# Expert weights loaded from ScalarE's queue at the start and split by ScalarE and VectorE in a hybrid attention and mixture-of-experts kernel

## The chip, the cores and the metric

The kernel runs on one core of a Trainium2 chip, in one launch. The metric is device time in microseconds (us) of that core, from many engines at once: TensorE (PE in the profile, its weight loads PEld), VectorE (DVE), ScalarE (ACT), GpSimd (POOL) and SyncE (SP), which issues most of the transfers. Engines meet only at semaphores. TensorE's clock has two levels here, 1.2 and 2.4 GHz; the profile gives the granted share of the higher one.

## The reference

The input x is 32 images of 16 x 16 positions and 96 channels. Three residual blocks follow one another:

```
x = x + window_attention(group_norm(x))     # 8x8 windows, 12 heads of 8, softmax
t = x as 256 tokens per image
t = t + delta_attention(layer_norm(t))      # per image: features of k and v, an 8x8 matrix per head,
                                            # a Gaussian mask, lambda from four small vectors
t = t + experts(layer_norm(t))              # 4 experts, top 2 by a softmax gate, 96 -> 384 -> 96, exact gelu
```

All is float32. The weights of the experts are ew1 (4 x 96 x 384) and ew2 (4 x 384 x 96).

## The kernel before

The work has two phases. In the first, 16 blocks of two images (512 tokens) go through the two attentions; in the second, 16 tiles of 512 tokens go through the experts. The change touches the opening of the program and the first phase; the second phase reads what it prepares.

**The expert weights.** A float32 product in the second phase is made of float32r parts: the rounded weight and the remainder that the rounding leaves. For the up projection three tiles are packed so that one matmul of 128 rows carries several partial products: `up_a`, `up_b` (128 x 4 x 384 each, 1536 columns) and `up_c` (128 x 3 x 128, 384 columns). For the down projection `down_parts[0]` is the rounded weight and `down_parts[1]` the remainder (128 x 4 x 3 x 96, 1152 columns each). The raw weights are loaded into staging places `stage_a`, `stage_b`, `stage_c` and `down_w`, which lie in the far end of `t2_all`, still unused then (lines 129 to 133). Four large loads (0.19 to 0.58 MB) and twelve small ones (32 rows x 128 columns, into `stage_c`) count up `experts_loaded` (lines 524 to 531). GpSimd then writes the rounded parts, five copies, in iteration 0 (`first_weight_parts`, lines 726 to 736) and the remainders, three subtractions, in iteration 1 (`second_weight_parts`, lines 738 to 748), each in its own place of GpSimd's list (lines 703 to 716). VectorE's `residual2` waits for the remainders, because it writes into `t2_all` (line 1479).

**The first phase.** Every engine walks the same list of 17 iterations (`schedule`, line 436), each with its own hand-written order of steps. Iteration number b = 2k + u works at once on five blocks: it normalises block b + 2 (`norm`: transposes of x, group statistics, projections of q and k and their split into three bfloat16 parts), packs and projects v for b + 1 (`project`), runs the window attention of b in four pairs of windows (`attend`), finishes the window attention of b - 1 and starts the delta attention of it (`tail_a`), and finishes that of b - 2 (`tail_b`). So iteration 0 has neither tail, iteration 1 has `tail_a`, and from iteration 2 on both are there. Iterations 2 to 13 are a hardware loop; the others are written out.

One pair of windows passes through `scores_of` on TensorE (line 824), `maxima` and `max_parts` on VectorE, `max_transpose` on TensorE, `pack_max` on ScalarE (line 1210), `shifted_scores` on TensorE (line 844), `exp_probs` on ScalarE (line 1216) and `pv` on TensorE (line 859). ScalarE's list for an iteration is at lines 1281 to 1307, VectorE's at 1582 to 1612, TensorE's at 1006 to 1052. `keep_busy` (line 982) issues matmuls of 512 columns whose result nobody reads; where there is no `tail_b` each of iterations 0 and 1 has eight of them.

**The transfers.** SP issues nearly all of them, one after another, and waits in its list where data isn't there yet: `pack` (line 469) stores the parts of q and k of a block to DRAM and loads them back in the layout of the heads, `fetch` (line 509) loads x of a block for the normalisation into one of two buffers, `fetch_residual` (line 515) the same x for the residual. The list begins at line 495: x of blocks 0 and 1, nine small weights, pack(0,0), x of block 2 (`fetch(1, 0)`), the residual of block 0, pack(0,1), the sixteen expert loads, x of block 3 (`fetch(1, 1)`), the residual of block 1, two bias columns, then the loop. ScalarE's queue issues only the q, k, v weights of the window attention with their bias and four lambda vectors (`load_setup`, line 1169).

**The opening.** Before the list of iterations each engine has a hand-written one: TensorE at lines 1055 to 1092, ScalarE at 1309 to 1330, VectorE at 1626 to 1667, GpSimd at 607 to 773. It normalises blocks 0 and 1 and works out constants: the key rows (`pad_keys`, `clear_keys`), the mask `attn_mask` from `gauss` and a column `lam_col`, and the gate weights folded into the projection. `lam_col` comes from the lambda vectors in a chain over VectorE (`lam_prod`, `lam_sum`), ScalarE (`lam_exp`), VectorE (`lam_dif`, `lam_keep`) and TensorE (line 1078) back to VectorE (line 1661); TensorE goes on to the transposes at line 1081 only when it has been copied. `consts_ready` counts GpSimd's constants, the last of them at line 768.

## Time and profile before

| what | us |
|---|---|
| median of 3 runs | 664.08 |
| lowest, highest | 658.3, 666.32 |
| profiled execution, its time | 664.83 |
| profiled execution, its span | 662.8 |
| PE busy in it | 603.0 (91%) |
| DVE busy | 515.0 (78%) |
| ACT busy | 501.1 (76%) |
| POOL busy | 121.6 (18%) |

The span runs from the first to the last instruction; the time of the execution holds what lies around it too. Times in rows are counted from the span's start. Busy shares are means over the whole span, so they say little about one stage. In rows of a timeline the columns are start, duration from the first to the last of the merged instructions, engine, line, operation, what it writes <- reads, shapes, how many; in brackets how long the engine stood idle before it and what ended that. SPq and ACTq rows are issues of transfers.

### The profile page before, as it was taken

What the parts mean: (1) busy time and instruction counts of PE and PEld (TensorE: products, weight loads), DVE (VectorE), ACT (ScalarE), POOL (GpSimd) and SP (SyncE); (2) the same over time, 40 slices, a digit from 0 to 9 for tenths busy, and PEclk for the clock granted to TensorE, in tenths of its full rate; (3) what the DMA queues carried; (4) which work ended last, traced back from release to release, by engine and by line L of the source; (5) the groups of instructions that cost most, each with busy time, mean ns of one, the idle gap of its engine ahead of it and who ended that gap; (6) DMA issues with size and microseconds to landing.
All of it is one profiled execution on the core that took longest, in us unless ns stands there. A gap on an engine that the chain in (4) does not pass through costs nothing.

```text
span 662.8 us, 19935 instructions
## 1 busy us (share of the span) xinstructions
PE 603.0 (91%) x6864; PEld 426.0 (64%) x6864; DVE 515.0 (78%) x1346; ACT 501.1 (76%) x871; POOL 121.6 (18%) x292
## 2 busy tenths in 40 slices
PE   5777999999999999999989879899999999999995
PEld 2355667767777766777656556566666666666663
DVE  4756488888888888888755866988888888888885
ACT  2354578788778787778846278798989898989983
POOL 5404421223321223321222413000000000000000
PEclk9687599999999999999979988999999999999998
DMA  1885646644545644545500330344434444444431
GB/s 47 214 179 125 167 102 158 167 132 117 141 125 150 166 133 116 136 124 144 155 14 3 71 101 16 81 100 96 95 95 95 95 95 100 97 95 95 106 76 24
DMA packets 65534, 72.09 MB, mean 109 GB/s; under 512 B 36250, under 2 KB 56284, under 8 KB 63964
## 3 DMA queue, kind: packets, MB, share of 16 engines
q1 hardware_dynamic: 65290, 71.53, 43.7%
q8 instruction: 20, 0.33, 0.2%
q10 hardware_dynamic: 210, 0.11, 0.1%
q14 instruction: 14, 0.11, 0.1%
HBM read 40.02 MB, written 22.15 MB: 94 GB/s over the span
## 4 chain that ended last, share of the span: by engine, by line
PE 58%; DVE 22%; issue 7%; ACT 5%; SPq 3%; POOL 2%; POOLq 1%; DVEq 1%; DMA 1%; ACTq 0%
PE ps L979 7%; PE ps L980 6%; PE ps L956 6%; PE ps L958 5%; PE ps L957 5%; PE ps L918 4%; SPq L454 3%; PE ps L971 3%; PE ps L809 3%; PE ps L986 2%; PE ps L833 2%; PE ps L944 2%; DVE hidden_part L1703 2%; DVE neg_max L1411 2%; DVE h L1499 2%
## 5 line engine op out<-in xcount | busy, mean ns | idle before, releaser
L1703 DVE TENSOR_TENSOR hidden_part<-hidden,hidden_part 128x512 fp32r<-128x512 f32 x192 | 128.7, 689 | 43.4 <-ACT hidden_part L1342 35.2
L1341 ACT ACTIVATE hidden<-ps,up_bias 128x512 f32<-128x512 f32 x192 | 132.2, 689 | 30.6 <-PE ps L980 30.5
L1342 ACT ACTIVATE hidden_part<-ps,up_bias 128x512 fp32r<-128x512 f32 x192 | 130.9, 682 | 0.0
L979 PE MATMUL ps<-in_a,up_a 128*128 128x512 f32 x192 | 83.5, 435 | 0.0
L956 PE MATMUL ps<-hidden_part,down_part 128*96 128x512 f32 x192 | 76.6, 399 | 1.8 <-DVE hidden_part L1703 1.6
L980 PE MATMUL ps<-in_b,up_b 128*128 128x512 f32 x192 | 76.3, 397 | 0.0
L958 PE MATMUL ps<-hidden_part,down_part 128*96 128x512 f32 x192 | 76.1, 396 | 0.0
L957 PE MATMUL ps<-hidden_part,down_part 128*96 128x512 f32 x192 | 75.4, 393 | 0.0
L1411 DVE TENSOR_REDUCE neg_max<-ps 128x12 f32<-128x768 f32 x64 | 61.0, 953 | 13.4 <-PE ps L833 11.7
L1221 ACT ACTIVATE probs<-ps 128x768 f32<-128x768 f32 x64 | 51.4, 804 | 24.2 <-PE ps L854 24.1
L1213 ACT ACTIVATE q_packed<-ps 24x768 bf16<-24x768 bf16 x64 | 51.3, 802 | 14.2 <-PE ps L842 12.1
L979 PEld LDWEIGHTS ps<-in_a,up_a 128*128 128x128 f32 x192 | 36.5, 190 | 20.7 <-issue 11.9
L871 PEld LDWEIGHTS ps<-probs,v_heads 128*32 128x32 f32 x1536 | 33.1, 115 | 20.0 <-issue 14.3
L871 PE MATMUL ps<-probs,v_heads 128*32 128x64 f32 x1536 | 40.7, 230 | 3.4 <-ACT probs L1221 1.6
L640 POOL TENSOR_TENSOR gn_rstd<-gn_var,minus_half 96x2 f32<-96x2 f32 x16 | 11.2, 702 | 164.5 <-DVE gn_var L1391 164.5
L956 PEld LDWEIGHTS ps<-hidden_part,down_part 128*96 128x96 f32 x192 | 31.1, 162 | 15.5 <-issue 4.4
L980 PEld LDWEIGHTS ps<-in_b,up_b 128*128 128x128 f32 x192 | 36.6, 191 | 5.6
L958 PEld LDWEIGHTS ps<-hidden_part,down_part 128*96 128x96 f32 x192 | 31.0, 162 | 13.5
L957 PEld LDWEIGHTS ps<-hidden_part,down_part 128*96 128x96 f32 x192 | 31.1, 162 | 12.2
L833 PE MATMUL ps<-k_split,q_packed 96*64 96x128 bf16 x768 | 34.6, 227 | 3.9 <-DVE neg_max L1411 3.9
L1397 DVE TENSOR_TENSOR rest_room<-ps,parts_room 96x512 f32<-96x512 f32 x32 | 21.8, 683 | 20.7 <-ACT parts_room L1194 20.6
L854 PE MATMUL ps<-q_packed,k_split 120*64 120x64 bf16 x1536 | 37.7, 201 | 0.1
(194 smaller groups left out, 1186.4 us busy)
## 6 DMA issues: line engine op xcount, KB each, us to landing
mix_rows<-mix_dram SPq DMA_DIRECT2D x16, 768.0 KB, 5.4
parts_dram<-parts_room SPq DMA_DIRECT2D x32, 288.0 KB, 2.7
q_packed<-parts_dram SPq DMA_DIRECT2D x16, 576.0 KB, 4.5
k_split<-parts_dram SPq DMA_DIRECT2D x32, 288.0 KB, 5.6
parts_dram<-parts_room SPq DMA_DIRECT2D x32, 192.0 KB, 2.5
in_c<-in_a SPq DMA_DIRECT2D x64, 64.0 KB, 4.4
x_in<-in_x SPq DMA_DIRECT2D x64, 48.0 KB, 4.0
parts_dram<-parts_room SPq DMA_DIRECT2D x32, 96.0 KB, 2.4
```

Of the source, the lines that this page charges most:

```text
L871: last = pe.matmul(o_ps[g * VW:(g + 1) * VW, r * NIT + at:r * NIT + at + T], v_heads[u][:, w, hp, :], probs[p % 2][:, hp, w2 * T:(w2 + 1) ...
L956: pe.matmul(out, w_parts[0], x_parts[0], start=start, stop=False)
L957: pe.matmul(out, w_parts[1], x_parts[0], start=False, stop=False)
L958: return pe.matmul(out, w_parts[0], x_parts[1], start=False, stop=stop)
L979: pe.matmul(up_bank(u, n), up_a[:, e, cols], in_a[u][:, :], start=False, stop=False)
L980: pe.matmul(up_bank(u, n), up_b[:, e, cols], in_b[u][:, :], start=False, stop=True).then_inc(up_ready, 1)
L1213: act.activation(q_packed[u][KROWS:KROWS + MROWS, :, p * TP:(p + 1) * TP], max_ps.unsqueeze(1).broadcast_to([MROWS, HP, TP]), ACT.Copy).th ...
L1221: act.activation(probs[p % 2][:, :, :].rearrange("p (b h) t -> p b (h t)", b=2), pT_ps, ACT.Exp, scale=SCALE).then_inc(probs_ready, 1)
L1341: act.activation(hidden[n % 4][:, :], up_bank(u, n), ACT.Gelu, bias=bias).then_inc(hidden_ready, 1)
L1342: act.activation(hidden_parts[n % 4][0][:, :], up_bank(u, n), ACT.Gelu, bias=bias)\
L1411: dve.tensor_reduce(neg_max[:, :].rearrange("p (b h) -> p b h", b=2), s_ps, AX.X, ALU.max, negate=True)\
L1703: dve.tensor_tensor(hidden_parts[n % 4][1][:, :], hidden[n % 4][:, :], hidden_parts[n % 4][0][:, :].bitcast(F32), ALU.subtract).then_inc(h ...
```

## The change

- Of the sixteen expert loads, the four large ones are issued from ScalarE's queue, right behind the q, k, v weights and the lambda vectors; the twelve small ones from SP ahead of pack(0,0). SP's `fetch(1, 1)` moves up, directly behind `fetch(1, 0)`.
- GpSimd's eight weight operations go. ScalarE makes the five rounded copies in iteration 0 at four places of its list (`weight_rounding`), VectorE the three remainders in iteration 1 (`weight_remainder`). `residual2` loses its wait.
- In the opening, the lambda chain and the mask's exponential come earlier on VectorE, ScalarE and TensorE, `clear_keys(1)` goes ahead of block 0's statistics, `pad_keys(0)` and block 1's remainders behind the mask, and TensorE's filling matmuls are placed anew (3, 6 and 6 become 3 and 8).

The diff, without the removed functions of GpSimd (they stand above, lines 726 to 748):

```diff
@@ -504,6 +504,9 @@
             load(bproj1[C:C + 1, 0:C], bp1.rearrange("(a n) -> a n", a=1), weights_loaded)
+            for n in range(NE * CH):
+                e, c, r = n // CH, n % CH, n % 4
+                load(stage_c[r * REST:(r + 1) * REST, n // 4, :], ew1[e, 64:C, c * 128:(c + 1) * 128], experts_loaded)
             pack(0, 0)
...
@@ -519,17 +522,9 @@
             fetch(1, 0)
+            fetch(1, 1)
             fetch_residual(0, 0)
             pack(0, 1)
-            load(stage_a[0:C, :, :], ew1.rearrange("e c n -> c e n"), experts_loaded)
-            load(stage_a[C:128, :, :], ew1[:, 64:C, :].rearrange("e c n -> c e n"), experts_loaded)
-            load(stage_b[64:128, :, :], ew1[:, 0:64, :].rearrange("e c n -> c e n"), experts_loaded)
-            load(down_w[:, :, :, :].rearrange("p e c n -> p (e c) n"),
-                 ew2.rearrange("e (c p) n -> p (e c) n", p=128), experts_loaded)
-            for n in range(NE * CH):
-                e, c, r = n // CH, n % CH, n % 4
-                load(stage_c[r * REST:(r + 1) * REST, n // 4, :], ew1[e, 64:C, c * 128:(c + 1) * 128], experts_loaded)
-            fetch(1, 1)
             fetch_residual(0, 1)
...
@@ -702,10 +697,6 @@
                     gn_rstd_of(*after(k, u, 2))
-                if is_block(k, u, 0):
-                    first_weight_parts()
-                if is_block(k, u, 1):
-                    second_weight_parts()
                 if is_block(k, u, 1):
...
@@ -722,30 +713,6 @@
                 pool.wait_ge(zeros_set, u + 2)
-
...
 
...
@@ -1070,20 +1037,19 @@
             v_proj(0, 0, 1)
-            q_proj(0, 1)
-            keep_busy(TAIL_B, 3)
-            k_proj(0, 1)
-            keep_busy(TAIL_B, 6)
             pe.wait_ge(lam_keep_ready, 1)
             pe.matmul(lam_ps, head_rows[:, :], lam_keep[:, :], start=True, stop=True).then_inc(lam_col_ready, 1)
+            keep_busy(TAIL_B, 3)
+            q_proj(0, 1)
+            k_proj(0, 1)
             pe.wait_ge(weights_loaded, 16 * 9)
...
             pe.wait_ge(v_copied, 2)
-            keep_busy(TAIL_B, 6)
-            pe.wait_ge(k_rest, 2)
+            keep_busy(TAIL_B, 8)
+            pe.wait_ge(k_rest, 1)
             pe.wait_ge(wq1T_copied, 2)
...
@@ -1172,6 +1138,12 @@
                     act.dma_start(lam_in[:, n, :], a).then_inc(lam_loaded, 16)
+                for dst, src in ((stage_a[0:C, :, :], ew1.rearrange("e c n -> c e n")),
+                                 (stage_a[C:128, :, :], ew1[:, 64:C, :].rearrange("e c n -> c e n")),
+                                 (stage_b[64:128, :, :], ew1[:, 0:64, :].rearrange("e c n -> c e n")),
+                                 (down_w[:, :, :, :].rearrange("p e c n -> p (e c) n"),
+                                  ew2.rearrange("e (c p) n -> p (e c) n", p=128))):
+                    act.dma_start(dst, src).then_inc(experts_loaded, 16)
 
...
@@ -1264,6 +1236,19 @@
 
+            def weight_rounding(n):
+
+                if n == 0:
+                    act.wait_ge(experts_loaded, 16 * EXPERT_LOADS)
+                    act.activation(down_parts[0][:, :, :, :], down_w, ACT.Copy).then_inc(weight_part1, 1)
+                    act.activation(up_c[:, :, :], stage_c, ACT.Copy).then_inc(weight_part1, 1)
+                elif n == 1:
+                    act.activation(up_b[64:128, :, :], stage_b[64:128, :, :], ACT.Copy).then_inc(weight_part1, 1)
+                elif n == 2:
+                    act.activation(up_b[0:64, :, :], stage_a[0:64, :, :], ACT.Copy).then_inc(weight_part1, 1)
+                else:
+                    act.activation(up_a[:, :, :], stage_a, ACT.Copy).then_inc(weight_part1, 1)
+
             def exp_gate():
...
@@ -1273,6 +1258,7 @@
                 drained = tail_a and not attend
+                splitting = is_block(k, u, 0)
 
...
@@ -1285,6 +1271,7 @@
                 when(project, copy_v, *j, 1)
+                when(splitting, weight_rounding, 0)
                 when(attend, pack_max, k, u, 0)
...
@@ -1295,22 +1282,29 @@
                 when(attend, exp_probs, k, u, 1)
+                when(splitting, weight_rounding, 1)
                 when(tail_a, copy_oT, *a)
...
                 when(norm, first_part, *n, 0)
+                when(splitting, weight_rounding, 2)
                 when(attend, pack_max, k, u, 3)
...
                 when(tail_a, copy_h1T, *a)
+                when(splitting, weight_rounding, 3)
 
...
             copy_xT(0, 0)
+            act.wait_ge(lam_sums, 1)
+            act.activation(lam_exp[:, :], lam_sum[:, :], ACT.Exp).then_inc(lam_exps, 1)
             act.wait_ge(consts_ready, 2)
...
             copy_xT(0, 1)
+            act.wait_ge(offs_sq_ready, 1)
+            act.activation(gauss[:, :], offsets_sq[:, :], ACT.Exp, scale=-2.0).then_inc(gauss_ready, 1)
             first_part(0, 0, 0)
...
@@ -1319,12 +1313,8 @@
             copy_v(0, 0, 1)
-            act.wait_ge(lam_sums, 1)
-            act.activation(lam_exp[:, :], lam_sum[:, :], ACT.Exp).then_inc(lam_exps, 1)
             first_part(0, 1, 0)
             first_part(0, 1, 1)
-            act.wait_ge(offs_sq_ready, 1)
-            act.activation(gauss[:, :], offsets_sq[:, :], ACT.Exp, scale=-2.0).then_inc(gauss_ready, 1)
             act.wait_ge(wq1T_ready, 1)
...
@@ -1476,7 +1466,6 @@
                 pair = (2 * k + u) * NP
-                dve.wait_ge(weight_part2, 3)
                 dve.wait_ge(y1_ready, nth(k, u))
...
@@ -1525,6 +1514,21 @@
 
+            def weight_remainder(n):
+
+                if n == 0:
+                    dve.wait_ge(weight_part1, 1)
+                    dve.tensor_tensor(down_parts[1][:, :, :, :], down_w, down_parts[0][:, :, :, :].bitcast(F32),
+                                      ALU.subtract).then_inc(weight_part2, 1)
+                elif n == 1:
+                    dve.wait_ge(weight_part1, 2)
+                    dve.tensor_tensor(up_c[:, :, :], stage_c, up_c[:, :, :].bitcast(F32),
+                                      ALU.subtract).then_inc(weight_part2, 1)
+                else:
+                    dve.wait_ge(weight_part1, 5)
+                    dve.tensor_tensor(up_b[64:128, :, :], stage_b[64:128, :, :], up_b[64:128, :, :].bitcast(F32),
+                                      ALU.subtract).then_inc(weight_part2, 1)
+
             def gate_shift(group):
...
@@ -1574,6 +1578,7 @@
                 drained = tail_a and not attend
+                splitting = is_block(k, u, 1)
 
...
@@ -1597,14 +1602,17 @@
                 when(norm, gn_var_of, *n)
+                when(tail_b, copy_fold, *b)
                 when(is_block(k, u, 0), place_gate)
-                when(tail_b, copy_fold, *b)
+                when(splitting, weight_remainder, 0)
                 when(drained, gate_compare, 0)
...
                 when(tail_b, residual2, *b)
+                when(splitting, weight_remainder, 1)
                 when(tail_a, residual1, *a)
...
                 when(tail_b, norm2, *b)
+                when(splitting, weight_remainder, 2)
                 when(norm, rest_of, *n, 0)
...
@@ -1631,32 +1639,29 @@
             last.then_inc(wqk0_ready, 1)
+            clear_keys(1)
             gn_stats_of(0, 0)
...
             gn_var_of(0, 0)
+            dve.wait_ge(lam_loaded, 16 * 4)
+            dve.tensor_tensor(lam_prod[:, :, :], lam_in[:, 0:4:2, :], lam_in[:, 1:4:2, :], ALU.mult)\
+                .then_inc(setup_step, 1)
             dve.tensor_copy(offsets_f[:, :], offsets[:, :]).then_inc(setup_step, 1)
+            dve.wait_ge(setup_step, 2)
+            dve.tensor_reduce(lam_sum[:, :], lam_prod[:, :, :], AX.X, ALU.add).then_inc(lam_sums, 1)
+            dve.tensor_tensor(offsets_sq[:, :], offsets_f[:, :], offsets_f[:, :], ALU.mult).then_inc(offs_sq_ready, 1)
             gn_stats_of(0, 1)
             gn_spread_of(0, 1)
+            dve.wait_ge(lam_exps, 1)
+            dve.tensor_tensor(lam_dif[:, :], lam_exp[:, 1:2], lam_exp[:, 0:1], ALU.subtract).then_inc(setup_step, 1)
+            dve.wait_ge(setup_step, 3)
+            dve.tensor_scalar(lam_keep[:, :], lam_dif[:, :], 1.0 - LAMBDA_INIT, None, ALU.add)\
+                .then_inc(lam_keep_ready, 1)
             rest_of(0, 0, 0)
...
             third_part(0, 0, 1)
-            dve.wait_ge(lam_loaded, 16 * 4)
-            dve.tensor_tensor(lam_prod[:, :, :], lam_in[:, 0:4:2, :], lam_in[:, 1:4:2, :], ALU.mult)\
-                .then_inc(setup_step, 1)
-            dve.wait_ge(setup_step, 2)
-            dve.tensor_reduce(lam_sum[:, :], lam_prod[:, :, :], AX.X, ALU.add).then_inc(lam_sums, 1)
-            dve.tensor_tensor(offsets_sq[:, :], offsets_f[:, :], offsets_f[:, :], ALU.mult).then_inc(offs_sq_ready, 1)
-            pad_keys(0)
-            rest_of(0, 1, 0)
-            rest_of(0, 1, 1)
-            dve.wait_ge(lam_exps, 1)
-            dve.tensor_tensor(lam_dif[:, :], lam_exp[:, 1:2], lam_exp[:, 0:1], ALU.subtract).then_inc(setup_step, 1)
-            dve.wait_ge(setup_step, 3)
-            dve.tensor_scalar(lam_keep[:, :], lam_dif[:, :], 1.0 - LAMBDA_INIT, None, ALU.add)\
-                .then_inc(lam_keep_ready, 1)
-            clear_keys(1)
             dve.wait_ge(lam_col_ready, 1)
...
@@ -1664,6 +1669,9 @@
             dve.wait_ge(setup_step, 4)
+            pad_keys(0)
+            rest_of(0, 1, 0)
+            rest_of(0, 1, 1)
             pad_keys(1)
...
```

## Rows read from the trace of the kernel before

**Rows 1.** Busy time by stage: stretch, length, busy by engine (instructions), PEclk, DMA share, GB/s.

```profile
50.60:58.10 7.50, 4.11 (x97) 2.87 (x91) 5.84 (x11) 3.79 (x8) 2.77 (x2) 0.92 0.36 76
58.10:81.00 22.90, 22.03 (x239) 14.97 (x241) 10.76 (x34) 11.52 (x18) 12.69 (x13) 0.51 0.65 157
81.00:101.10 20.10, 18.32 (x349) 14.26 (x348) 16.53 (x60) 15.61 (x29) 5.18 (x15) 1.00 0.50 126
```

**Rows 2.** Timeline of TensorE, opening to iteration 2.

```profile
29.65 0.37 PE L1081 MATMUL ps<-ident,wqkv 97*96 97x97 f32 x1 [2.64 <-DVE lam_col L1661]
...
32.54 0.38 PE L1089 MATMUL ps<-gate_w,wproj1T 96*97 96x4 f32 x2
...
33.46 0.53 PE L833 MATMUL ps<-k_split,q_packed 96*64 96x128 bf16 x12
...
36.88 0.61 PE L789 MATMUL ps<-ident,x_in 128*96 128x128 f32 x4 [0.16 <-ACT v_heads L1206]
...
85.10 0.64 PE L789 MATMUL ps<-ident,x_in 128*96 128x128 f32 x4 [0.20 <-ACT v_heads L1206]
```

**Rows 3.** Chain of waits, 0 to 110 us: start, length, what.

```profile
55.82 2.24 DMA x_in<-in_x
```

**Rows 4.** Line 454's issues, 0 to 60 us: ns least/median/most, first and last start.

```profile
L454 SPq DMA_DIRECT2D t_all<-in_L_ffn_w x16: 421/450/5752, 38.9 to 53.4; - x16
```

**Rows 5.** Timeline of SP's queue, opening.

```profile
9.08 0.25 SPq L454 DMA_DIRECT2D bproj<-in_L_attn_proj_b  x1
15.37 4.38 SPq L466 DMA_DIRECT2D parts_dram<-parts_room  x6
...
21.98 1.19 SPq L454 DMA_DIRECT2D k_split<-parts_dram  x2
```

**Rows 6.** DMA issues from 22.6, 23.25 and 53.8 us: KB each, median us to landing.

```profile
k_split<-parts_dram SPq DMA_DIRECT2D x1, 288.0 KB, 6.1
...
x_in<-in_x SPq DMA_DIRECT2D x4, 48.0 KB, 4.9
...
x_in<-in_x SPq DMA_DIRECT2D x4, 48.0 KB, 2.2
```

**Rows 7.** Timeline of VectorE, opening to iteration 1.

```profile
8.35 0.75 DVE L1370 BATCH_NORM_STATS2 gn_stats<-xT 96x6 f32<-96x256 f32 x2 [2.48 <-ACT xT L1179]
...
23.61 0.69 DVE L1397 TENSOR_TENSOR rest_room<-ps,parts_room 96x512 f32<-96x512 f32 x1
...
26.87 2.62 DVE L1616 MEMSET k_split<- 96x3072 f32 x1 [0.59 <-issue]
...
56.37 0.36 DVE L1430 TENSOR_TENSOR o_norm<-ps,o_rden 128x192 f32<-128x192 f32 x1
```

**Rows 8.** Timeline of ScalarE, opening to iteration 1.

```profile
4.20 1.28 ACT L1179 ACT_TABLE_LOAD   x1 [4.20 <-issue]
7.72 0.59 ACT L1179 ACTIVATE xT<-ps 96x512 f32<-96x512 f32 x1 [2.24 <-PE ps L789]
...
36.76 0.80 ACT L1213 ACTIVATE q_packed<-ps 24x768 bf16<-24x768 bf16 x1
...
43.36 0.80 ACT L1213 ACTIVATE q_packed<-ps 24x768 bf16<-24x768 bf16 x1 [0.40 <-PE ps L842]
...
47.35 0.59 ACT L1194 ACTIVATE parts_room<-ps 96x512 bf16<-96x512 f32 x1 [0.56 <-PE ps L804]
47.98 0.80 ACT L1213 ACTIVATE q_packed<-ps 24x768 bf16<-24x768 bf16 x1
49.85 0.59 ACT L1194 ACTIVATE parts_room<-ps 96x512 bf16<-96x512 f32 x1 [1.06 <-PE ps L809]
...
51.74 0.79 ACT L1221 ACTIVATE probs<-ps 128x768 f32<-128x768 f32 x1
...
54.85 0.66 ACT L1206 ACTIVATE v_heads<-ps 64x192 f32<-64x192 f32 x2 [0.85 <-PE ps L820]
```

**Rows 9.** Timeline of GpSimd, last constant counted by consts_ready.

```profile
24.46 0.27 POOL L768 MEMSET fold_w<- 1x208 f32 x1
```

More of the change, by code:

```diff
@@ L724, in clear_values @@
                 pool.wait_ge(zeros_set, u + 2)
-            def first_weight_parts():
-                pool.wait_ge(experts_loaded, 16 * EXPERT_LOADS)
-                pool.tensor_copy(up_a[:, :, :], stage_a).then_inc(weight_part1, 1)
-                pool.wait_ge(weight_part1, 1)
-                pool.tensor_copy(up_b[0:64, :, :], stage_a[0:64, :, :]).then_inc(weight_part1, 1)
-                pool.tensor_copy(up_b[64:128, :, :], stage_b[64:128, :, :]).then_inc(weight_part1, 1)
-                pool.wait_ge(weight_part1, 3)
-                pool.tensor_copy(up_c[:, :, :], stage_c).then_inc(weight_part1, 1)
-                pool.tensor_copy(down_parts[0][:, :, :, :], down_w).then_inc(weight_part1, 1)
-                pool.wait_ge(weight_part1, 5)
-            def second_weight_parts():
-                pool.wait_ge(gn_rstd_ready, 4)
-                pool.tensor_tensor(up_b[64:128, :, :], stage_b[64:128, :, :], up_b[64:128, :, :].bitcast(F32),
-                                   ALU.subtract).then_inc(weight_part2, 1)
-                pool.wait_ge(weight_part2, 1)
-                pool.tensor_tensor(up_c[:, :, :], stage_c, up_c[:, :, :].bitcast(F32),
-                                   ALU.subtract).then_inc(weight_part2, 1)
-                pool.tensor_tensor(down_parts[1][:, :, :, :], down_w, down_parts[0][:, :, :, :].bitcast(F32),
-                                   ALU.subtract).then_inc(weight_part2, 1)
-                pool.wait_ge(weight_part2, 3)
             pool.memset(bproj1[:, :], 0.0).then_inc(zeros_set, 1)
```

## The prediction

> **What bounds the kernel now.** I cut the trace into stages where the program turns from one iteration to the next, and read busy time and granted clock of each [rows 1]. Iteration 0 starts with the first scores at 33.46 [rows 2]. Iteration 1 takes 50.6 to 81.0, which is 30.4 us, although it has less to do than iteration 2, which takes 20.1: the second half of the delta attention has not begun in it. The reader is to see that from 58.1 to 81.0 TensorE is busy 22.03 of 22.90 us at a granted clock of 0.51, that is at 1.2 GHz, where iteration 2 has 1.00, 2.4 GHz. Next comes the chain of waits. Just before 58.1 it holds a transfer of x_in, 55.82 to 58.06 [rows 3], and ahead of that SP's own issuing: TensorE stood still for block 3's input, which SP issued behind the sixteen expert weight loads. One of these took 5752 ns to issue, the median 450 [rows 4]; their issues began from 38.9 to 53.4. So a wait, and then 23 us on the low clock.
>
> The other lost stretch lies before iteration 0. Its packed keys were issued at 21.98 and 22.58 [rows 5], and the second transfer took 6.1 us [rows 6], so they were there at 28.7; TensorE reached the first scores only at 33.46. In between it waited for lam_col, to 29.65 [rows 2]; VectorE had cleared the second key set, 2.62 us, ahead of that copy [rows 7].
>
> **The change, part by part.** Everything is priced by when iteration 2 starts, 81.0 now. What follows it is the same in both kernels.
>
> *Start of iteration 0.* The lambda steps leave the path, and clear_keys(1) goes into a gap of VectorE of 2.48 us ahead of 8.35 [rows 7]; by its own 2.62 it costs 0.1 there. Against that, ScalarE issues four large loads more before its first instruction. At 0.6 us each, as SP's two k_split [rows 5], its table load moves from 4.20 to 6.6 and ends at 7.9, where the first copy stood at 7.72 [rows 8]: 0.2 lost. Two small lambda operations and a wait stand ahead of block 0's first remainder on VectorE; two at the 0.36 of a 128x192 operation [rows 7] would be 0.7, I take 0.3. So the keys land near 29.3. On TensorE, consts_ready now comes last, from GpSimd at 24.7 [rows 9]; behind it stand eight keep_busy (512 columns each: 1.7 us at 2.4 GHz, 3.4 at 1.2) and the gate matmuls, 0.9 from 32.54 to 33.46 [rows 2], so 27.3 to 29.0. I take 29.4, 4.1 earlier. The ends are 4.8 (nothing lost, 28.7) and nothing.
>
> SP's part: twelve small loads (the REST rows) stand ahead of pack(0,0), whose first store is at 15.37; SP is free from 9.33 [rows 5]. Twelve times 0.45 [rows 4] is 5.4, hidden with 0.6 to spare. Behind pack(0,0), from about 23.9, block 3's four x_in issues go ahead of the residual's and of pack(0,1): twelve loads and six stores of 0.6 end at 34.7, and with 2 for the stores to land, 1.5 to issue and 6.1 for the keys block 1 is packed at 44.3. Iteration 0 took 17.1, so iteration 1 asks for it at 46.5 at the earliest: hidden. The bias loads follow and have no early reader. Block 3's input is there 20 us before its use. GpSimd loses its eight weight operations, and VectorE's residual2 a wait that had long been met.
>
> *Rounding on ScalarE, iteration 0.* The trace has no such copy. 768 columns take 0.80 and 512 take 0.59 [rows 8], so 0.82 ns a column and 0.17 fixed: 1.43 for 1536 columns, 1.11 for 1152, 0.49 for 384. Three of the first, one of each other: 5.9 us. By the slope alone it is 5.0, by 0.80/768 for every column 6.4; I take 5.9. ScalarE's order is fixed, so I replay it by the idle time ahead of each step [rows 8]. The first two copies put pack_max 0 back by 1.6. The next costs 1.43 less the 0.40 that pack_max 2 waits anyway: 2.6. first_part of q absorbs 0.56: 2.1. The third is in front of pack_max 3, which has no idle: 3.5. first_part of k absorbs 1.06, the last copy adds 1.43, and a small wait goes: about 3.7 late at the last exponentials of block 0, 51.74 now. Behind those wait pv, copy_v of block 2, v_proj, the second copy_v (ending 55.51 now) and then the transposes of block 3. They stood at 58.1 for the DMA, and 55.6 is what this chain alone gives; with 3.7 it is 59.3. From the first scores that is 25.8 against 24.6: **1.2 lost**. If the copies hid wholly, 2.5 would be gained; at 6.4 us of copying it is 1.7 lost.
>
> *The rest of iteration 1.* Now 58.1 to 81.0, 22.9 us. At the high clock the same way, from the transposes at 85.10 to the end of iteration 2 at 101.1, took 16.0 [rows 1, 2]. Iteration 1 has no second half of the delta attention, but VectorE gets the remainders: 512 columns take 0.69 and 192 take 0.36 [rows 7], so 1.03 ns a column, hence 1.35, 0.56 and 1.75, together 3.7. They stand where iteration 2 has residual2 and norm2, so I take its 16.0: **6.9 gained**. Wholly on the path the remainders would take back 3.7. The lower end is 13.7, as iteration 0 took from its transposes at 36.88 to 50.6 without either half; the upper end is 22.9, the low clock again.
>
> *Sum.* 4.1 - 1.2 + 6.9 = 9.8 us. The profiled execution took 664.83 (span 662.8 and 2.03 around it): **655.0 us**. The median of the three runs is 0.75 below it; I leave the forecast on the profiled one. All low ends together give 648.3.
>
> **Where a rule speaks against it.** Block 2's x_in took 4.9 us behind other bytes where block 3's took 2.2 [rows 6], so company costs a small transfer up to 2.7. The Trainium skill, "DMA: Bandwidth & Descriptors", section "Issuing engines are not separate DMA queues", says that DMAs from ScalarE and SP run on the same 16 DMA engines and interleave, so another queue saves issue time alone. The rows agree that bytes cost each other time. By it the 1.7 MB, moved into the opening, would hold up block 1's x_in by at most those 2.7, and the sum would be 657.7.
>
> **Rivals.**
> *R1, the clock falls anyway.* In iteration 0 TensorE waits longer than before at pack_max 0, 2 and 3 and then at the late exponentials; before, the clock fell after such a stand-still [rows 1]. If iteration 1 then runs low throughout, the 6.9 stays away: **661.9**. Against it: iteration 1 no longer has a wait for x_in. The Trainium skill, "TensorE: Matmul & The Clock Gate", section "What's actually happening", says that the low clock is the default and that activity lifts it; by that a low stretch with TensorE at work would be short and R1 near the forecast's 655.0. The row differs, 96% busy at 0.51 over 22.9 us, so R1 keeps its full price.
>
> *R2, slower: the clock is low in iteration 0 as well.* A microsecond at the low clock costs 6.9/22.9 = 0.30. On R1, 2.9 is left of the gain; it is gone when 10 of the 26 us from the first scores to block 3's transposes are low. With twice that, 20 us, it is 661.9 + 6 = **668**. For it: the four rounding copies thin out just this stretch. Against it: eight keep_busy stand right ahead of it, and each iteration keeps its eight.
>
> *R3, the queue fills.* If the 5.75 us issue [rows 4] comes again in the opening, where SP has 0.6 to spare, pack(0,0) starts 5.1 late and, its stores then back to back, iteration 0 some 4.4 late: **659.4**. Against it: the large loads are then in ScalarE's queue, with nothing behind them there.
>
> *R4, the copies hide.* Iteration 1 as short as 13.7 and the 1.2 gone: **651.5**.
>
> **Chances.** Forecast 0.42 (its own range 651 to 658), R1 0.24, R2 0.09, R3 0.11, R4 0.14. The range 649 to 665 takes in the low ends of the sum but for the last 0.7, and leaves out most of R2 and the best of R4. Two per cent is 13.3 us, about what a measurement of this kernel can tell from no change. Faster by more than that means under 650.8, half of R4 and a tenth of the forecast: 0.12 with rounding. Slower by more means over 677.4, the far end of R2: 0.03. Within: 0.85.
>
> **What would show it.** Right: the first scores near 29.4; block 3's transposes some 26 us later, released by ScalarE's copy_v; a granted clock near 1.00 in iteration 1; copies of 1.1 to 1.5 us; iteration 2 starting near 71. Wrong: a clock near 0.5 in iteration 1 (R1), or from the first scores on (R2); a long issue on SP or ScalarE before 15 us (R3); copies at twice the price; or block 1's x_in landing so late that block 0's chain slides.

## The result and the profile after

The changed kernel takes 658.86 us, the median of 20 runs (655.25 to 662.83), beside 663.59 for the kernel before in the same batches (20 runs, 658.3 to 666.32): the ratio is 0.9942, with a 95% interval from 0.992 to 0.9964. The gain is there, but it is a little under half of what was forecast: 4.7 us between the medians. The profiled execution took 660.0 (span 658.2), against 664.83: 4.8 less, where the sum of the forecast was 9.8.

The windows of the kernel after: first the stages as in [rows 1], which are iteration 0, iteration 1 up to block 3's transposes, the rest of iteration 1, iteration 2; then the same time cut where the clock changes. Columns: from:to, length, then busy us and count of PE, PEld, DVE, ACT, POOL, then the granted clock, the DMA engines' busy share, GB/s.

```profile
31.07:50.19 19.12, 15.05 (x273) 9.42 (x274) 8.42 (x28) 14.43 (x21) 0.89 (x2) 0.82 0.71 166
50.19:58.12 7.93, 5.66 (x99) 3.95 (x92) 4.05 (x7) 5.16 (x10) 0.00 (x0) 0.73 0.52 135
58.12:75.89 17.77, 15.46 (x239) 10.13 (x238) 13.22 (x40) 10.98 (x18) 5.03 (x6) 0.83 0.44 115
75.89:95.66 19.77, 18.35 (x347) 14.29 (x346) 16.78 (x61) 16.03 (x30) 5.18 (x15) 1.00 0.50 131
...
53.90:60.30 6.40, 6.27 (x86) 4.47 (x79) 3.12 (x10) 3.18 (x7) 0.00 (x0) 0.50 0.69 193
60.30:70.90 10.60, 8.46 (x174) 5.99 (x171) 9.76 (x29) 7.60 (x11) 4.57 (x5) 0.98 0.31 69
70.90:74.20 3.30, 3.30 (x8) 1.25 (x8) 1.74 (x5) 0.59 (x1) 0.46 (x2) 0.51 0.37 102
```

The 22.90 us at a clock of 0.51 [rows 1] have become 17.77 at 0.83. Two shorter stretches at 1.2 GHz are left in iteration 1, the first of them beginning ahead of block 3's transposes; iteration 0 has one as well, from 37.00 to 43.70. TensorE's timeline of the kernel after shows a stand-still ahead of each of the two:

```profile
27.31 3.21 PE L953 MATMUL ps<-ident_b 128*128 128x512 bf16 x8 [1.95 <-POOL fold_w L735]
...
31.07 0.53 PE L800 MATMUL ps<-k_split,q_packed 96*64 96x128 bf16 x12
...
53.52 0.79 PE L838 MATMUL ps<-probs,v_heads 128*32 128x64 f32 x24 [1.71 <-ACT probs L1193]
...
58.12 1.06 PE L756 MATMUL ps<-ident,x_in 128*96 128x128 f32 x4
...
70.77 1.89 PE L776 MATMUL ps<-xh,wqk 97*96 97x512 f32 x2 [1.54 <-DVE rest_room L1387]
```

The second line answers to the first scores at 33.46 [rows 2], the fourth to block 3's transposes at 58.1, which no longer wait for a transfer. So iteration 0 starts 2.4 us earlier, the way to the transposes takes 27.05 instead of 24.64 (2.4 lost), the rest of iteration 1 17.77 instead of 22.85 (5.1 gained). Iteration 2 starts at 75.89 instead of 80.95. What follows takes the same in sum (584.1 and 583.9 us of the profiled executions), though not in its parts. Up to the last transposes of x, which start at 298.51 instead of 304.91, the changed kernel wins another 1.3 us; from there to the end of the span it takes 359.7 instead of 357.9.

That last part is worth a look before the experiments. But for the wait of `residual2` no edit in this document touches the work in it, and yet it takes 354.7 to 359.9 us in the profiled executions of the thirteen kernels. They stand in the order of the granted clock of its first 130 us: 0.99 in the shortest, 0.97 in the two of 355.8 and 356.1, 0.95 in those of 357.9 to 358.7, 0.93 in those of 359.3 to 359.9. What sets this clock is not shown. So the stages in front say what an edit does there, and up to 5 us between two single executions can come from behind them.

The start lost its time at block 1's x_in. In the chain of waits of the kernel after (start, length, what):

```profile
5.40 6.29 DMA x_in<-in_x
...
11.73 0.64 PE ps L756 x4
```

And among the DMA issues of its stretch 5.3 to 6 us (KB each, median us from issue to landing):

```profile
t_all<-in_L_ffn_w ACTq DMA_DIRECT2D x1, 384.0 KB, 8.0
t_all<-in_L_ffn_w ACTq DMA_DIRECT2D x1, 192.0 KB, 6.6
x_in<-in_x SPq DMA_DIRECT2D x2, 48.0 KB, 6.1
```

Block 1's x_in, 48 KB a piece, took 6.1 us beside the large weight loads. Its transposes stood at 9.69 before and stand at 11.73 now. On TensorE they come ahead of the matmul that block 0's variance waits for, so block 0's chain slides with them: its `gn_var` stands at 12.93 now (the first line of VectorE's timeline below), where VectorE's timeline of the kernel before has

```profile
11.02 0.15 DVE L1391 TENSOR_SCALAR gn_var<-ps 96x2 f32<-96x2 f32 x1 [0.42 <-PE ps L798]
```

The delay goes on to GpSimd, where the constants that TensorE waits for stand behind block 1's `gn_rstd`. The last of them ended at 24.7 [rows 9]; GpSimd's timeline of the kernel after has it 2.5 later:

```profile
19.80 0.70 POOL L635 TENSOR_TENSOR gn_rstd<-gn_var,minus_half 96x2 f32<-96x2 f32 x1 [3.69 <-DVE gn_var L1381]
...
26.98 0.27 POOL L735 MEMSET fold_w<- 1x208 f32 x1
```

Behind it come eight filling matmuls, most of them at 1.2 GHz (3.21 us, at 27.31 in TensorE's timeline above), the gate matmuls and the first scores. ScalarE's timeline of the kernel after has a second delay, the table load, which puts the first copy 0.6 later. It lies behind the first: VectorE had `gn_spread` of block 0 done at 11.2, and TensorE came to its matmul only at 12.64, behind block 1's transposes. Further on stand the five rounded copies and the exponentials they push:

```profile
4.15 2.77 ACTq L1146 DMA_DIRECT2D t_all<-in_L_ffn_w  x4
7.02 1.28 ACT L1151 ACT_TABLE_LOAD   x1 [7.02 <-issue]
8.31 0.59 ACT L1151 ACTIVATE xT<-ps 96x512 f32<-96x512 f32 x1
...
34.36 1.16 ACT L1243 ACTIVATE down_part<-t_all 128x1152 fp32r<-128x1152 f32 x1
35.43 0.51 ACT L1244 ACTIVATE up_c<-t_all 128x384 fp32r<-128x384 f32 x1
...
42.33 1.48 ACT L1246 ACTIVATE up_b<-t_all 64x1536 fp32r<-64x1536 f32 x1
...
50.26 1.47 ACT L1250 ACTIVATE up_a<-t_all 128x1536 fp32r<-128x1536 f32 x1
...
52.67 0.79 ACT L1193 ACTIVATE probs<-ps 128x768 f32<-128x768 f32 x1
```

VectorE's timeline of the kernel after shows where the remainders stand, the third of them right ahead of block 3's rest of q:

```profile
12.93 0.15 DVE L1381 TENSOR_SCALAR gn_var<-ps 96x2 f32<-96x2 f32 x1 [1.74 <-PE ps L765]
...
63.31 1.34 DVE L1521 TENSOR_TENSOR down_part<-t_all,down_part 128x1152 fp32r<-128x1152 f32 x1
...
65.45 0.54 DVE L1525 TENSOR_TENSOR up_c<-t_all,up_c 128x384 fp32r<-128x384 f32 x1
...
68.24 1.75 DVE L1529 TENSOR_TENSOR up_b<-t_all,up_b 64x1536 fp32r<-64x1536 f32 x1
70.03 0.69 DVE L1387 TENSOR_TENSOR rest_room<-ps,parts_room 96x512 f32<-96x512 f32 x1
```

### The profile page after: what moved, and what is told of

It reads as the page before. It is cut to its first block, busy times and chain, and to the rows that moved or that the text cites. A ratio compares the mean times of both kernels' runs of the same rounds, so it can differ in the third digit from the quotient of the medians.

```text
span 658.2 us, 19911 instructions
## 1 busy us (share of the span) xinstructions
PE 599.0 (91%) x6860; PEld 422.8 (64%) x6860; DVE 515.6 (78%) x1349; ACT 506.4 (77%) x876; POOL 112.7 (17%) x284
## 4 chain that ended last, share of the span: by engine, by line
PE 58%; DVE 21%; ACT 7%; issue 7%; POOL 2%; DMA 2%; POOLq 1%; SPq 1%; DVEq 1%; ACTq 0%
PE ps L946 7%; PE ps L947 6%; PE ps L923 6%; PE ps L925 5%; PE ps L924 5%; PE ps L885 4%; PE ps L800 3%; PE ps L938 3%; PE ps L776 2%; DVE neg_max L1401 2%; PE ps L911 2%; DVE ln_stats L1430 2%; DVE hidden_part L1711 2%; PE ps L895 2%; DVE h L1488 2%
## 5 line engine op out<-in xcount | busy, mean ns | idle before, releaser
L838 PE MATMUL ps<-probs,v_heads 128*32 128x64 f32 x1536 | 39.3, 225 | 4.8 <-ACT probs L1193 2.8
L953 PE MATMUL ps<-ident_b 128*128 128x512 bf16 x96 | 31.7, 459 | 7.3 <-DVE ident_b L1636 5.4
```

What stands on the lines that cost most here:

```text
L838: last = pe.matmul(o_ps[g * VW:(g + 1) * VW, r * NIT + at:r * NIT + at + T], v_heads[u][:, w, hp, :], probs[p % 2][:, hp, w2 * T:(w2 + 1) ...
```

## The experiments

Times are medians; ratios are to the kernel before in the same batch. The places in the traces are those above: first scores, block 3's transposes, start of iteration 2 (after: 31.07, 58.12, 75.89). Single executions of the same opening differ: the five kernels with that of the changed kernel (it, and experiments 2, 3, 4 and 7) have their first scores between 30.86 and 32.35, the four with the large loads moved back (1, 6, 8 and 9) between 29.37 and 30.26. So the way to the transposes is always counted from the first scores of the same execution.

**1. Large loads behind the first copy.** The loop over the four loads becomes a function `load_experts` of its own.

```diff
             load_setup()
             copy_xT(0, 0)
+            load_experts()
```

> The changed kernel with its four large loads issued from ScalarE behind the first copy of block 0's transposes instead of ahead of it. Theory A (the large loads, 1.7 MB in the opening, delay block 1's x_in and with it everything behind): the last x_in lands 2.2 to 2.5 us after its issue instead of 6.3, TensorE's transposes of block 1 start near 9.8 instead of 11.73, the first scores come near 29.1 instead of 31.07, and the time is 2.0 lower than the changed kernel's, near 656.9, a ratio of 0.990 to the kernel before. Rival B (the granted clock takes back what the opening gives, since TensorE is sparse until iteration 2): the first scores come earlier, but the ratio stays at 0.994.

Measured: 657.91 us, 0.9913 (0.9881 to 0.9945), 8 runs. First scores 29.37, transposes 56.29, iteration 2 at 74.12: 1.7 earlier, and kept to iteration 2. The DMA issues of this kernel around 5.2 to 6.5 us have

```profile
x_in<-in_x SPq DMA_DIRECT2D x2, 48.0 KB, 2.2
```

and ScalarE's table load is back at 4.21. So the trace confirms that the loads held up the opening. TensorE's timeline of it shows what the first scores wait for now, still GpSimd's last constant and the eight filling matmuls:

```profile
25.25 3.29 PE L953 MATMUL ps<-ident_b 128*128 128x512 bf16 x8 [2.98 <-POOL fold_w L735]
```

The packed keys, issued at 22.32 and 22.92, had landed by 28.3. The median is 0.95 lower than after's, and its interval can't tell that from nothing.

**2. Splitting back on GpSimd, early loads and opening kept.** The four `weight_rounding` and three `weight_remainder` steps go, the functions of the kernel before come back.

```diff
+                if is_block(k, u, 0):
+                    first_weight_parts()
+                if is_block(k, u, 1):
+                    second_weight_parts()
...
-                when(splitting, weight_rounding, 0)
...
-                when(splitting, weight_remainder, 2)
```

> The changed kernel with the five copies and three remainders given back to GpSimd, in the places that they had before; the early loads and the new opening stay. Theory A (ScalarE's copies lie on the path of iteration 0): block 3's transposes start 22 to 24 us behind the first scores instead of 27.05, and the time falls by 2 to 4 us, to about 656, ratio 0.988. Rival B (the clock): the stretch gets shorter, TensorE has the same low stretches of 3 to 7 us, and what is gained is under 1 us: 0.993. Rival C (GpSimd beside VectorE slows VectorE's small operations, as two of 1.4 to 1.6 us instead of 0.17 showed before): slower than the changed kernel, 0.996.

Measured: 657.2 us, 0.991 (0.9881 to 0.994), 12 runs. From the first scores (31.42) to the transposes (54.16) it takes 22.74, 4.3 less than after's 27.05. ScalarE's timeline of it has the late exponentials of block 0

```profile
48.85 0.79 ACT L1221 ACTIVATE probs<-ps 128x768 f32<-128x768 f32 x1
```

17.43 behind the first scores, where after has 21.60: 4.2 us is the price of the copies on ScalarE, against copies on GpSimd. From the exponentials to the transposes it takes 5.31, nearly as long as after's 5.45, and TensorE's clock falls there as well (0.65 from 50.00 to 54.16), although TensorE waits only 0.67 us for the exponentials. So that low stretch does not need the late copies. What is won is given back in two stages, as the windows of this kernel show (columns as above):

```profile
31.42:54.16 22.74, 18.70 (x361) 12.32 (x360) 13.26 (x35) 13.91 (x25) 6.91 (x7) 0.86 0.72 178
54.16:73.94 19.78, 15.49 (x241) 10.70 (x239) 10.13 (x37) 11.71 (x19) 9.49 (x9) 0.85 0.44 115
73.94:97.96 24.02, 23.14 (x347) 18.70 (x347) 16.73 (x60) 15.77 (x29) 5.11 (x15) 0.76 0.42 107
```

GpSimd's timeline of it says why iteration 1 is longer:

```profile
61.25 3.45 POOL L736 TENSOR_TENSOR up_b<-t_all,up_b 64x1536 fp32r<-64x1536 f32 x1
64.78 1.02 POOL L739 TENSOR_TENSOR up_c<-t_all,up_c 128x384 fp32r<-128x384 f32 x1
65.77 2.60 POOL L741 TENSOR_TENSOR down_part<-t_all,down_part 128x1152 fp32r<-128x1152 f32 x1
68.45 0.20 POOL L643 TENSOR_TENSOR ln_var<-ln_mv,ln_eps 128x4 f32<-128x4 f32 x1
```

The mean and variance that `ln_var` reads were there at 64.6, but GpSimd stood in its subtractions until 68.4, and VectorE's h waited 3.27 us for `ln_rstd`. The clock then was 0.50 from 72 to 85. Iteration 3 starts at 97.96, later than after's 95.66; that the time is no higher lies in the last part, which took 354.7 us here and 359.7 in after. The two places for the splitting end within each other's intervals.

**3. The third remainder behind the rest of k.**

```diff
-                when(splitting, weight_remainder, 2)
                 when(norm, rest_of, *n, 0)
...
                 when(norm, rest_of, *n, 1)
+                when(splitting, weight_remainder, 2)
```

> The changed kernel with the last of VectorE's remainders (1.75 us) moved behind block 3's two remainders of q and k, at the end of iteration 1. Theory A (it holds up block 3's remainder of q and so the projection of k, for which TensorE stood idle 1.54 us before the clock fell): that idle time goes, the low stretch from 70.9 to 74.2 with it, and the time falls by 1.5 to 3 us, ratio 0.990 to 0.992. Rival B (the projection would wait for ScalarE's first part anyway): no change, 0.994.

Measured: 656.23 us, 0.9899 (0.9864 to 0.9934), 6 runs. The rest of iteration 1 takes 15.55 us (59.28 to 74.83) instead of 17.77. TensorE's wait for the rest of q is 0.83 instead of 1.54, and the low stretch behind it is gone. The windows of this kernel:

```profile
59.28:62.00 2.72, 2.72 (x43) 2.10 (x42) 1.81 (x8) 1.49 (x4) 0.00 (x0) 0.50 1.01 289
62.00:74.83 12.83, 11.14 (x199) 7.58 (x197) 10.34 (x33) 9.51 (x15) 3.43 (x6) 0.99 0.38 93
```

One operation of 1.75 us in the wrong place had cost 2.2 in this stage, and the forecast's 16.0 for it is met. The profiled execution's last part was short as well (355.8 us), so its time says less than the stage does.

**4. Two rounding steps at the head of iteration 0.**

```diff
                 when(project, second_part, *j, 1)
+                when(splitting, weight_rounding, 0)
+                when(splitting, weight_rounding, 1)
```

(and taken out at their old places.)

> The changed kernel with ScalarE's first two rounding steps (down_parts[0] and up_c, then the first copy into up_b, 3.15 us) moved to the head of iteration 0, behind block 1's second parts, where ScalarE stands idle 4.02 us before its copy_v at 32.10. Theory A (what of the copies lies between pack_max and the late exponentials is paid in full): block 3's transposes 24 to 25.5 us behind the first scores instead of 27.05, the time 1.5 to 3 us lower than the changed kernel's, ratio 0.988 to 0.991. Rival B (as with the copies on GpSimd, 4.3 us won there came out as 1.7 in the end: a shorter iteration 0 is given back at the low clock): under 1 us, 0.993.

Measured: 654.31 us, 0.9864 (0.9838 to 0.9889), 6 runs; better than either theory had it. From the first scores (31.92) to the transposes (55.53) it takes 23.61, 3.4 less than after's, although ScalarE copies as much: the exponentials stand 18.30 behind the first scores, and 5.31 follow them as in experiment 2. At the head of the iteration ScalarE waits anyway, for v (in the kernel after 4.02 us ahead of copy_v at 32.10). The rest of iteration 1 stays at 17.82.

**5. The kernel before with x of block 3 fetched early, and nothing else.**

```diff
             fetch(1, 0)
+            fetch(1, 1)
             fetch_residual(0, 0)
             pack(0, 1)
...
-            fetch(1, 1)
             fetch_residual(0, 1)
```

> The kernel before with one edit: block 3's x_in is fetched right behind block 2's, so ahead of the expert loads. The forecast's reading (the wait for x_in is what lets the clock fall in iteration 1): block 3's transposes at 55.6 to 56 instead of 58.1, a granted clock near 1.00 from there on, iteration 2 at 71 to 73 instead of 81: 8 to 9 us, 655, ratio 0.987. Rival B (iteration 1 has too little TensorE work for the high clock, with or without the wait): the clock still falls to 0.5 for most of iteration 1, 2.5 us gained, 661, ratio 0.996.

Measured: 661.13 us, 0.9971 (0.9938 to 1.0003), 12 runs. The wait for x_in is gone (transposes at 55.30, 21.98 behind the first scores), yet the rest of iteration 1 takes 20.19. The windows of this kernel:

```profile
55.30:60.30 5.00, 3.33 (x63) 2.32 (x61) 4.53 (x13) 3.10 (x5) 4.81 (x4) 0.97 0.43 56
60.30:70.60 10.30, 9.65 (x118) 6.77 (x121) 6.83 (x18) 4.70 (x7) 9.15 (x8) 0.52 0.78 219
```

TensorE has gaps (3.33 busy of 5.00), then the clock falls again. So the rival's reading and time came, and the forecast's did not: without the wait for x_in the clock still falls in iteration 1. What is of use for the copies: from the late exponentials (51.20) to the transposes it takes 4.10 here, at a clock of 1.00.

**6. Moves 1, 3 and 4 together.**

> The changed kernel with three moves together: the large loads behind the first copy, the first two rounding steps at the head of iteration 0, the last remainder at the end of iteration 1. Theory A (three separate shortfalls that add up): first scores near 29.4, block 3's transposes 24 to 25.5 us later, the rest of iteration 1 15.5 us, iteration 2 starting at 69 to 70.5 instead of 75.89: 5 to 6 us below the changed kernel, 653 to 654, ratio 0.984. Rival B (the clock takes back half): iteration 2 at 72, 656, ratio 0.988.

Measured: 652.65 us, 0.9833 (0.9803 to 0.9864), 6 runs. Scores 29.71, transposes 53.33, iteration 2 at 69.16, 6.7 before after's; the three alone gave 1.7, 3.4 and 2.2, 7.3 together.

**7. Four fillers instead of two at the `spare` places of iterations 0 and 1.** Work is added that nobody reads.

```diff
-                spare(2, 3, 4)
+                spare(4, 3, 4)
```

(the same at the three other places.)

> The changed kernel with four filling matmuls instead of two at each of the four places of iterations 0 and 1: eight more an iteration, at 0.22 us each at the high clock 1.7 us of TensorE work an iteration. Theory B (the low stretches of these iterations, 37 to 43.7, 54 to 60.3 and 71 to 74, set the time): they vanish or halve and the time falls by 2 to 4 us, ratio 0.989. Theory A (iterations 0 and 1 wait for ScalarE and VectorE, so the clock costs little where TensorE waits anyway): between 1 us lower and 2 us higher, ratio 0.993 to 0.997.

Measured: 658.14 us, 0.9917 (0.9897 to 0.9938), 6 runs. The clock in iteration 0 rises from 0.82 to 1.00, as the windows of this kernel show:

```profile
30.86:49.84 18.98, 14.29 (x281) 8.60 (x282) 8.64 (x29) 14.87 (x22) 0.89 (x2) 1.00 0.70 167
```

From the scores to the transposes it still takes 27.20 us (27.05), but in other parts: the exponentials stand 21.04 behind the scores instead of 21.60, and 6.16 follow them instead of 5.45, since the clock is 0.50 again from 54 on and the four fillers there take 1.89 us. So the low clock of iteration 0 had cost about 0.6 us, little, as TensorE mostly waits for ScalarE there. What fillers would do for the low stretch behind the exponentials this run can't say, for they did not lift its clock.

**8. The three moves with three fillers.**

> The three moves together with three filling matmuls instead of two at each place. If the clock still costs something behind the three moves (Theory B), 1 to 2 us below the three moves alone, ratio 0.982; if it does not (Theory A), within 1 us of them.

Measured: 653.84 us, 0.9851 (0.982 to 0.9882), 6 runs, against 0.9833 for the three moves alone: no help.

**9. The three moves, and the third rounding step at the head as well.**

```diff
                 when(splitting, weight_rounding, 1)
+                when(splitting, weight_rounding, 2)
```

> The three moves together, and ScalarE's third rounding step (1.48 us) at the head of iteration 0 too, so that 4.6 us of copies stand where ScalarE has 4.0 idle. Theory A (only what lies behind pack_max is paid): copy_v 0.6 late, pack_max 3 1.5 earlier; block 3's transposes 0.5 to 1 us earlier than with three moves (23.6 behind the first scores), 652, ratio 0.982. Rival (the head has no room): 0.5 to 1 us slower than the three moves, 0.9845.

Measured: **649.51 us, 0.9784 (0.9742 to 0.9826)**, 6 runs (648.75 to 652.6), beside 664.29 for the kernel before in that batch. This beats both kernels, the one before by 2.2% (1.7 to 2.6). Its windows:

```profile
29.89:54.77 24.88, 20.52 (x361) 13.86 (x360) 12.47 (x35) 15.47 (x27) 0.89 (x2) 0.79 0.67 165
54.77:69.74 14.97, 12.92 (x239) 8.77 (x238) 12.05 (x39) 11.17 (x18) 3.43 (x6) 1.00 0.52 135
```

Iteration 0 is no shorter than with the three moves (24.88 against 23.62), the rest of iteration 1 is (14.97, all at 2.4 GHz, against 15.83). Iteration 2 starts at 69.74, no earlier than theirs, so theory A's reason did not come, and the lead of 3 us over them lies behind it. In the profiled executions 2.6 us of it are in the last part, 356.1 instead of 358.7, which the edit does not touch; the two intervals overlap. That the fourth move helps is not shown.

**10. The kernel before with the new opening alone** (TensorE, ScalarE without the loads, VectorE).

> The kernel before with the new opening alone: lambda chain, clear_keys, pad_keys and filling matmuls in the changed kernel's places, the expert loads, the fetch and GpSimd's splitting as before. Theory A (each part counts by its own wait): first scores at 29.2 to 29.6 instead of 33.46, since no large load disturbs block 1's x_in; block 3's x_in still comes behind the expert loads, near 55, so TensorE stands still for 3 to 4 us and most of the 4 us are swallowed: ratio 0.994 to 0.998. Rival (the opening's gain is carried through, because SP starts earlier too): 0.993 or below.

Measured: 660.63 us, 0.993 (0.9895 to 0.9965), 12 runs. First scores 29.43, what the forecast had for the start. The gain was expected to end at the wait for x_in, but passed through: SP was ahead as well, x_in was issued at 51.39 instead of 53.90, and iteration 2 starts at 75.28. TensorE's timeline of it still has the wait:

```profile
55.54 0.64 PE L789 MATMUL ps<-ident,x_in 128*96 128x128 f32 x4 [3.14 <-DMA x_in<-in_x]
```

**11. The kernel before with the opening and the early fetch.**

> The kernel before with the new opening and the early fetch of block 3, without the two moves of the weights (loads on SP behind pack(0,1), splitting on GpSimd). Theory A: first scores near 29.4, block 3's transposes 22 us later, iteration 2 at 71 to 72; 3 to 4 us below the early fetch alone (661.1), so 657 to 658, ratio 0.991: as fast as the whole change, whose moves of the weights then give nothing. Rival (moving the weights off GpSimd and SP is what pays): 0.995 or above.

Measured: 662.33 us, 0.9986 (0.9956 to 1.0016), 12 runs. By the medians the two together are worth less than the opening alone; the intervals overlap by a hair. Scores 29.91, transposes 52.72, but the rest of iteration 1 takes 25.24. GpSimd's timeline of it:

```profile
57.54 1.46 POOL L729 CAST up_a<-t_all 128x1536 fp32r<-128x1536 f32 x1 [16.86 <-DMA t_all<-in_L_ffn_w]
...
62.58 1.14 POOL L735 CAST down_part<-t_all 128x1152 fp32r<-128x1152 f32 x1
63.80 0.69 POOL L640 TENSOR_TENSOR gn_rstd<-gn_var,minus_half 96x2 f32<-96x2 f32 x1
```

and ScalarE's:

```profile
64.80 1.09 ACT L1186 ACTIVATE xh<-xT,gn_shift,gn_rstd 96x256 f32<-96x256 f32 x2 [4.92 <-POOL gn_shift L643]
```

Block 3's variance was ready at 57.5. GpSimd stood waiting for the weights until 57.54, made its five copies, and came to `gn_rstd` only at 63.80. With the opening and x_in early, GpSimd's queue is the bound.

## Why the prediction was off

The parts that the prediction named are those that moved: the wait for x_in went, the start came forward, the copies cost part of it. Three terms were mis-sized: 4.1 - 1.2 + 6.9 was 2.4 - 2.4 + 5.1. And its reading of the largest one, that the wait for x_in is what brings the low clock, was wrong by itself, as experiment 5 shows.

**Start of iteration 0, forecast 4.1, measured 2.4.** The step that failed is "0.2 lost" with the sum "29.4, 4.1 earlier". It priced ScalarE's later table load and left out what the large loads do to block 1's x_in: 6.1 us instead of 2.2. The last sign of being wrong that the prediction lists came in full, block 0's chain slid by 1.9 us. The table load came at 7.02 for a forecast 6.6, and the first copy 0.6 late, but that lay behind the other delay. Experiment 1 gives back 1.7 by moving the loads, experiment 10 reaches 29.43 without them. That these meet the 29.4 is luck in part: the forecast had the keys land last, near 29.3, and TensorE ready by 29.0; in experiment 1 the keys were there at 28.3, and TensorE came to the scores at 29.37, since GpSimd's last constant was 0.5 late and the fillers ran mostly at 1.2 GHz. The twelve small loads on SP were hidden as priced: experiment 1 keeps them. The Trainium skill, "DMA: Bandwidth & Descriptors", section "Issuing engines are not separate DMA queues", speaks against this part of the change, and the trace agrees with it, 6.1 against 2.2 us. The prediction had put it in a sentence by itself and left it out of the sum; by it the sum would have been 657.7. Its "at most those 2.7" was too low for the transfer, which lost 3.9, and too high for the first scores, which lost 1.7.

**Rounding on ScalarE, forecast 1.2 lost, measured 2.4.** The copies were sized well: 1.48, 1.16 and 0.51 us for 1.43, 1.11 and 0.49. So was the replay: the late exponentials of block 0 stood at 52.67, 21.60 behind the first scores, 3.3 later than before, for "about 3.7". What failed is "with 3.7 it is 59.3": it let the chain behind the exponentials run in the 3.86 us that its 55.6 gives. It took 5.45, with TensorE's clock at 0.50 from 53.9 on. At a clock of 1.00 it takes 4.10 (experiment 5), so most of the 1.6 is the clock. It looks as if the late copies brought the clock down, since TensorE stood still 1.71 us for the exponentials, but experiment 2 has the low clock and 5.31 without any copy on ScalarE. Why the clock falls there stays open. That the copies themselves push the exponentials is shown by experiments 2 and 4, which have them at 17.43 and 18.30.

**Rest of iteration 1, forecast 6.9, measured 5.1.** The step that failed is "They stand where iteration 2 has residual2 and norm2, so I take its 16.0". The sum of the remainders was right (1.34, 0.54, 1.75 for 1.35, 0.56, 1.75), the place was not. The third lies in the queue ahead of the rest of q, for which k_proj on TensorE waits. Experiment 3 moves it and has 15.55.

**GpSimd's eight operations, put at nothing.** The 6.9 was booked for the wait for x_in, and the early fetch that ends it does not earn it alone: with the fetch early and GpSimd as before, the kernel before is at 0.9971 (experiment 5), and with the new opening too at 0.9986 (0.9956 to 1.0016, experiment 11). Experiment 2 adds to the latter only that the weights are loaded early (and drops a wait of `residual2`), and has 0.991 (0.9881 to 0.994). So with the new opening, what makes the fetch count is that GpSimd doesn't stand waiting for weights when block 3's `gn_rstd` is due. Which engine then splits them made no measurable difference at the places of the change; at the better places of experiment 6 ScalarE and VectorE are ahead (0.9833, 0.9803 to 0.9864), with the large loads moved as well.

**The rivals.** R1's clock came in part: 6.4 and 3.3 us at 0.50 and 0.51 where it had the whole iteration; its 661.9 is above the time, and the stand-still at the late exponentials that it named is not needed for the low clock (experiment 2). R2 needed time lost through a low clock in iteration 0. The clock there was 0.82, 6.7 us of it low, which is 2.0 at R2's price of 0.30; experiment 7 gives back 0.6. R3 fell: the twelve issues took 5.44 us from 9.57 on, as priced, and none was long. R4 had the copies hidden; in experiment 4 two of the steps are, in another place.

## What to carry to other kernels

Work moved onto an engine that "has time" costs what stands behind it in that engine's order: the same copies cost 3.4 us more or less in their stage, and one remainder 2.2, by their place alone. So put such steps where the engine already waits, and look for the consumer next in line. Large loads with a distant use belong behind the small ones that the opening waits for; another queue did not keep them apart here (6.1 against 2.2 us). When a wait is removed, ask which in-order queue is next: here GpSimd, which waited for weights with a short operation of the critical path behind it. And a forecast that a moved stage will run at the high clock needs a run of its own: here the clock fell again without the wait that had stood ahead of it (experiment 5).

## What the runs showed of the hardware

Small operations of GpSimd took longer beside VectorE's remainders. GpSimd's timeline of the kernel after:

```profile
63.54 1.68 POOL L635 TENSOR_TENSOR gn_rstd<-gn_var,minus_half 96x2 f32<-96x2 f32 x1 [21.56 <-DVE gn_var L1381]
...
68.26 1.79 POOL L644 COPY ln_mean<-ln_mv 128x4 f32<-128x4 f32 x1
```

In experiment 2, with no remainder on VectorE, the first took 0.69; in experiment 3, with the third remainder elsewhere, the second took

```profile
69.53 0.19 POOL L644 COPY ln_mean<-ln_mv 128x4 f32<-128x4 f32 x1
```

and `gn_rstd`, still beside the first remainder, again 1.68. Both run to the end of the VectorE operation beside them or just past it (65.2 and 64.65; 70.05 and 69.99). It goes the other way too: in the kernel before, VectorE's cast of a 128x12 tile, 0.16 us elsewhere, took 1.57 from 70.86 to 72.4, beside a subtraction of GpSimd that ended at 72.4. What the two engines share was not looked into.

TensorE's clock can stay at 1.2 GHz with the engine at work without a gap: in experiment 2 it was granted 0.50 from 72 to 85, and TensorE was busy 13.00 of these 13.00 us.

A two-input subtraction of 64 x 1536 takes 3.45 us on GpSimd and 1.75 on VectorE, while the rounding copy takes the same on GpSimd (1.46) and ScalarE (1.48).
